# Product-key ring: the masks of GpSimd move to VectorE, which reads the exponential from SBUF

## The chip, the core and the metric

The program runs on one core of a Trainium2 chip. The metric is the device time of one execution in microseconds. Three runs of the kernel before took 5408.9, 5417.75 and 5429.46 us; the median is 5417.75 us. The engines are TensorE (PE), VectorE (DVE), ScalarE (ACT), GpSimd (POOL) and SyncE (SP). Each takes its own instructions in order and waits on semaphores that the others raise.

## The reference, cut to what matters

Two layers run over 8 sequences of 512 tokens with 128 channels. The change lies in the feed-forward part of the second layer, which is computed twice (`peer_a` and `peer_b`). For each token and each of 8 heads it picks the best 16 of 64 keys in two lists, adds every pair, keeps the best 16 sums, and mixes the experts' values of those with softmax weights:

```python
scores_a = jnp.einsum('bthd,hsd->bths', h, keys_a)
scores_b = jnp.einsum('bthd,hsd->bths', h, keys_b)
top_a_s, top_a_i = jax.lax.top_k(scores_a, K)
top_b_s, top_b_i = jax.lax.top_k(scores_b, K)
prod_s = top_a_s[..., :, None] + top_b_s[..., None, :]
...
top_scores, top_pos = jax.lax.top_k(prod_s_flat, K)
...
top_weights = jax.nn.softmax(top_scores, axis=-1)
sel_v = expert_v[top_expert_idx]
weighted_v = jnp.einsum('bthk,bthkd->bthd', top_weights, sel_v)
```

## The kernel before

The kernel gathers nothing. For every token it finds a threshold that lies between the 16th and the 17th best sum. TensorE then forms all 64 x 64 sums with the threshold already taken off, ScalarE takes their exponential, everything below the threshold is set to zero, and a product with the experts' values mixes the rest. A sum at or above the threshold is at or above 0, and its exponential at or above 1.

One call of `sequence` handles a sequence in 128 **slots**. A slot is two heads by 128 sums by 512 tokens, in two banks of PSUM: a 128 x 1024 f32 tile. Slot `s` goes through these instructions:

- TensorE: `sums(s)` (L1721), two bf16 products into the banks `pair_banks(s)`. There are three pairs of banks (`DEPTH = 3`), so slot `s` writes where slot `s - 3` was.
- ScalarE: `exponential` (L1852), from PSUM into the tile `weight`, a ring of eight slots in SBUF.
- A mask, by one of three engines. The letter of the slot in a table says which one, and `masker(p)` reads it. **D**: VectorE compares the sums in PSUM with 0 and multiplies the exponential by the answer, in one instruction (L1608). **P**: GpSimd compares the exponential with 1 into the tile `mask` (L1686), and multiplies by it (L1689). **A**: ScalarE first writes a large value for each sum below 0 into the tile `below` (L1867), TensorE takes it off the sums (`lower`, L1728), and only then comes the exponential, a slot later than in the order of the others.
- TensorE: `mix(q)` (L1743), once for two slots, four f32 products with 32 columns of the experts' values. It is issued six slots behind the sums (`MIX_LAG = 6`) and waits for all masks of its two slots.

`sums(p)` waits until the banks of slot `p - 3` are free: for a P slot until its exponential is done, for a D slot until VectorE's mask is done, for an A slot until its late exponential is done.

```python
if p >= DEPTH:
    before = p - DEPTH + 1
    who = masker(p - DEPTH)
```

Beside its own 128 slots a sequence prepares the next one (`ahead`) and finishes the one before (`behind`). The preparation from slot 21 on (`FIRST_TILE`) is the **selection**: four tiles of 128 tokens, one every 24 slots. VectorE takes the best eight of the lists (L1485, L1530), strikes them out (L1490), and takes the next eight, at fixed slots of a tile; GpSimd adds the candidate pairs (L1673); VectorE picks among them (L1535, L1485, L1490). At slot 125 it makes the threshold (`find_offset`). The output norm of the sequence before (L129, L1595, L1601) comes in the first ten slots. All of this stands in each engine's order after the mask of its slot. The letters come from `MASKERS_BUSY` in slots 21 to 118, from `MASKERS` in the others, and from `MASKERS_LAST` in the last sequence, which has no selection.

A stage calls `sequence` without slots once, then seven times with slots and selection (six of them in a loop), once without selection, and once for the last output norm.

## Time and profile before

| what | us |
|---|---|
| median of three runs | 5417.75 |
| the profiled execution | 5401.13 |
| its span, first to last instruction | 5399.1 |
| TensorE busy | 4655.3 (86%) |
| ScalarE busy | 3552.8 (66%) |
| VectorE busy | 3428.1 (63%) |
| GpSimd busy | 2567.5 (48%) |

The shares are means over stages with different limits. The two `peer` stages cover about 1540 to 3090 us and 3840 to 5390 us of the span. A group of the page has, after its bar, the busy time of all its instructions and the mean of one in ns, and then the idle time of the engine just ahead of them with what ended it. A timeline row has the start, the length, the engine, the line, and in brackets the wait ahead of it.

### The profile page before, as it was taken

Reading aid. Unit: us, or ns where it says so; the run is one execution under the profiler, and the core shown is the slowest. Engines: PE = TensorE matmul, PEld = TensorE weight load, DVE = VectorE, ACT = ScalarE, POOL = GpSimd, SP = SyncE. Lnnn points to the kernel's source line nnn. Section 1 sums busy time; section 2 is a strip of 40 time slices with the busy share of each in tenths; the row PEclk is TensorE's granted clock in tenths of the full one; section 3 lists DMA queues with packets and bytes.
Section 4 is the critical chain, followed back from the end, with each engine's and each line's share of the span. In section 5 each row is a group of like instructions: output and inputs, shape, how many; then the busy total and the mean of one; then the engine's idle time right before and its main releaser. Section 6 shows DMA issues by size and latency. Waiting matters only on the chain. (4 is left out here: it accounts for less than half of the span.)

```text
span 5399.1 us, 78929 instructions
## 1 busy us (share of the span) xinstructions
PE 4655.3 (86%) x26284; PEld 1789.5 (33%) x26548; DVE 3428.1 (63%) x11708; ACT 3552.8 (66%) x5403; POOL 2567.5 (48%) x1706
## 2 busy tenths in 40 slices
PE   5889999997858888888988799999588888889887
PEld 3545555554522222222222144444222222222221
DVE  4756666665666766676767733333577766767677
ACT  2246666663229888888988733333298888889887
POOL 1143345541118558656856410000185586567564
PEclk9989999998979999999999978878699999999999
DMA  2000000000000000000000000000000000000000
GB/s 56 0 5 1 1 1 1 1 1 1 0 1 1 1 1 1 1 1 1 1 1 1 1 1 1 1 1 1 1 1 1 1 1 1 1 1 1 1 1 16
DMA packets 19121, 15.45 MB, mean 3 GB/s; under 512 B 6864, under 2 KB 17040, under 8 KB 18704
## 3 DMA queue, kind: packets, MB, share of 16 engines
q1 hardware_dynamic: 14160, 7.45, 0.5%
q8 instruction: 227, 3.72, 0.3%
q10 hardware_dynamic: 4544, 2.73, 0.2%
q14 instruction: 190, 1.56, 0.1%
HBM read 8.08 MB, written 2.10 MB: 2 GB/s over the span
## 5 line engine op out<-in xcount | busy, mean ns | idle before, releaser
L1852 ACT ACTIVATE peer_a_weight<-psum 128x1024 f32<-128x1024 f32 x1024 | 993.5, 1033 | 129.6 <-PE psum L1721 124.2
L1852 ACT ACTIVATE peer_b_weight<-psum 128x1024 f32<-128x1024 f32 x1024 | 993.6, 1033 | 128.0 <-PE psum L1721 122.6
L1608 DVE SCALAR_TENSOR_TENSOR peer_a_weight<-psum,peer_a_weight 128x1024 f32<-128x1024 f32 x574 | 688.9, 1218 | 389.6 <-ACT peer_a_weight L1852 387.5
L1608 DVE SCALAR_TENSOR_TENSOR peer_b_weight<-psum,peer_b_weight 128x1024 f32<-128x1024 f32 x574 | 688.8, 1218 | 388.5 <-ACT peer_b_weight L1852 386.3
L1721 PE MATMUL psum<-peer_a_split_t,table 128*128 128x512 bf16 x1923 | 565.9, 390 | 119.8 <-DVE peer_a_weight L1608 56.5
L1721 PE MATMUL psum<-peer_b_split_t,table 128*128 128x512 bf16 x1923 | 567.2, 390 | 117.9 <-DVE peer_b_weight L1608 54.9
L1686 POOL TENSOR_SCALAR peer_b_mask<-peer_b_weight 128x1024 bf16<-128x1024 f32 x184 | 509.2, 2768 | 167.4 <-ACT peer_b_weight L1852 157.3
L1686 POOL TENSOR_SCALAR peer_a_mask<-peer_a_weight 128x1024 bf16<-128x1024 f32 x184 | 509.2, 2767 | 167.3 <-ACT peer_a_weight L1852 157.2
L1743 PE MATMUL psum<-peer_a_weight,w_expert 128*32 128x512 f32 x4096 | 549.6, 612 | 10.0 <-DVE peer_a_weight L1608 9.3
L1743 PE MATMUL psum<-peer_b_weight,w_expert 128*32 128x512 f32 x4096 | 548.8, 611 | 10.0 <-DVE peer_b_weight L1608 9.3
L944 ACT ACTIVATE att_probs<-psum,att_neg_max 128x128 f32<-128x128 f32 (+3 forms) x512 | 270.9, 529 | 331.0 <-DVE att_neg_max L690 330.3
L1266 ACT ACTIVATE lat_probs_t<-psum 128x256 f32<-128x256 f32 (+3 forms) x512 | 196.1, 438 | 440.8 <-PE psum L1195 440.8
L690 DVE TENSOR_REDUCE att_neg_max<-psum 128x1 f32<-128x128 f32 (+3 forms) x512 | 249.5, 487 | 349.6 <-PE psum L875 347.4
L1085 DVE TENSOR_REDUCE lat_neg_max<-psum 128x2 f32<-128x256 f32 (+3 forms) x256 | 198.9, 818 | 426.9 <-PE psum L1172 426.9
L1689 POOL TENSOR_TENSOR peer_b_weight<-peer_b_weight,peer_b_mask 128x1024 f32<-128x1024 f32 x184 | 393.1, 2137 | 15.3
L1689 POOL TENSOR_TENSOR peer_a_weight<-peer_a_weight,peer_a_mask 128x1024 f32<-128x1024 f32 x184 | 393.1, 2137 | 15.3
L873 PE MATMUL psum<-att_xn_t,att_query_t 128*128 128x128 f32 (+3 forms) x1024 | 387.2, 460 | 3.5 <-ACT att_query_t L923 3.3
L1721 PEld LDWEIGHTS psum<-peer_a_split_t,table 128*128 128x128 bf16 x2048 | 154.9, 99 | 668.1 <-issue 237.8
L1721 PEld LDWEIGHTS psum<-peer_b_split_t,table 128*128 128x128 bf16 x2048 | 155.2, 99 | 666.5 <-issue 236.8
L1867 ACT ACTIVATE peer_b_below<-psum 128x1024 bf16<-128x1024 f32 x266 | 273.2, 1027 | 39.9 <-PE psum L1721 38.1
L1867 ACT ACTIVATE peer_a_below<-psum 128x1024 bf16<-128x1024 f32 x266 | 273.2, 1027 | 39.9 <-PE psum L1721 38.1
L1185 PE MATMUL psum<-lat_masked,lat_key_t 32*128 32x512 f32 (+3 forms) x1024 | 246.8, 574 | 16.9 <-ACT lat_probs_t L1266 16.1
(390 smaller groups left out, 7408.7 us busy)
## 6 DMA issues: line engine op xcount, KB each, us to landing
out<-x_all SPq DMA_DIRECT2D x1, 2048.0 KB, 8.7
w_V<-in_V ACTq DMA_DIRECT2D x1, 512.0 KB, 9.0
w_att_Wv<-in_att_Wv ACTq DMA_DIRECT2D x1, 512.0 KB, 7.5
w_K<-in_K SPq DMA_DIRECT2D x1, 512.0 KB, 7.2
w_keys_diag<-in_keys_diag ACTq DMA_DIRECT2D x1, 512.0 KB, 7.8
w_att_Wo<-in_att_Wo SPq DMA_DIRECT2D x1, 512.0 KB, 10.5
wq_t<-in_att_Wq_t ACTq DMA_DIRECT2D x1, 512.0 KB, 10.4
w_expert<-in_expert SPq DMA_DIRECT2D x1, 512.0 KB, 8.7
```

Of the source, the lines that this page charges most:

```text
L690: nc.vector.reduce_max(neg_max[:, s % RING:s % RING + 1], banks[SCORES[s % DEPTH]][:, 0:width(s)], AX_X, negate=True).then_inc(max_ready, 1)
L873: nc.tensor.matmul(bank[:, 0:width(s)], query_t[:, h % 2, i * P:(i + 1) * P], key_t[:, lane, 0:width(s)], start=True, stop=False)
L944: nc.scalar.activation(probs[:, s % RING, 0:width(s)], banks[SCORES[s % DEPTH]][:, 0:width(s)], ACT.Exp, bias=neg_max[:, s % RING:s % RING ...
L1085: nc.vector.reduce_max(neg_max[:, quad % 2, i, 2 * pair:2 * pair + 2], psum[:, 2 * pair:2 * pair + 2, 0:(i + 1) * P], AX_X, negate=True).t ...
L1185: nc.tensor.matmul(banks[TURNED_SCORES[v % DEPTH]][:, 0:(TILES - j) * P], key_t[rows, seq % 2, j * P:(j + 1) * P], masked[rows, quad % MAS ...
L1608: nc.vector.scalar_tensor_tensor(e, pair_banks(s), 0.0, e, ALU.is_ge, ALU.mult).then_inc(dve_weight, 1)
L1686: nc.gpsimd.tensor_scalar(mask[:], e, 1.0, None, ALU.is_ge).then_inc(pool_mask, 1)
L1689: nc.gpsimd.tensor_tensor(e, e, mask[:], ALU.mult).then_inc(pool_weight, 1)
L1721: last = nc.tensor.matmul(pair_banks(p)[:, k, :], w["table"][:, h + k, c, :], split_t[:, h + k, :], start=True, stop=True)
L1743: last = nc.tensor.matmul(banks[MIX_BANK][32 * k:32 * (k + 1), :], w["expert"][:, c, :], weight[:, p % RING, k % 2, :], start=(c == 0), st ...
L1852: nc.scalar.activation(weight[:, p % RING, :, :], pair_banks(p), ACT.Exp).then_inc(ready, 1)
L1867: nc.scalar.activation(below[:, nth % 2, :, :], pair_banks(s), ACT.Relu, scale=-STEEP).then_inc(below_ready, 1)
```

## The change

Three things change. The tables no longer hold a P, and the A slots are four of sixteen in slots 21 to 118 and none elsewhere. VectorE's mask compares the exponential in SBUF with 1 where it compared the sums in PSUM with 0; it reads the same tile twice and writes it in place. And `sums` waits for the exponential of slot `p - 3`, and no longer for VectorE's mask of it. The lines of `after` below line 1720 stand one lower than those of `before`.

```diff
-MASKERS = "DADDDADD"
-MASKERS_BUSY = "PADAPDADPADDPDAD"
-MASKERS_LAST = "DDPDDDDD"
+MASKERS = "DDDDDDDD"
+MASKERS_BUSY = "DDADDDDADDADDDAD"
+MASKERS_LAST = "DDDDDDDD"
...
-                            nc.vector.scalar_tensor_tensor(e, pair_banks(s), 0.0, e, ALU.is_ge,
+                            nc.vector.scalar_tensor_tensor(e, e, 1.0, e, ALU.is_ge,
                                                            ALU.mult).then_inc(dve_weight, 1)
...
                             who = masker(p - DEPTH)
-                            if who == "P":
+                            if who == "A":
+                                pe.wait_ge(act_weight, masked_by(who, before))
+                            else:
                                 pe.wait_ge(expo_ready, before - masked_by("A", before))
-                            else:
-                                pe.wait_ge(dve_weight if who == "D" else act_weight,
-                                           masked_by(who, before))
```

On VectorE, at the start of the first selection of the first sequence with slots: `peer_a_gate_exp` is the last step before the selection, MAX and MATCH_REPLACE take the best of a list, and SCALAR_TENSOR_TENSOR is the mask.

```order
 L1627 RECIPROCAL peer_a_next_gate<-peer_a_gate_exp 128x32
+L1608 SCALAR_TENSOR_TENSOR peer_a_weight<-peer_a_weight 128x1024
 L1485 MAX peer_a_top<-psum 128x8 x8
-L1608 SCALAR_TENSOR_TENSOR peer_a_weight<-psum,peer_a_weight 128x1024
+L1608 SCALAR_TENSOR_TENSOR peer_a_weight<-peer_a_weight 128x1024
 L1490 MATCH_REPLACE peer_a_rest<-peer_a_top,psum 128x64 x8
-L1608 SCALAR_TENSOR_TENSOR peer_a_weight<-psum,peer_a_weight 128x1024
+L1608 SCALAR_TENSOR_TENSOR peer_a_weight<-peer_a_weight 128x1024
 L1530 MAX peer_a_top<-peer_a_rest 128x8 x8
-L1608 SCALAR_TENSOR_TENSOR peer_a_weight<-psum,peer_a_weight 128x1024 x3
+L1608 SCALAR_TENSOR_TENSOR peer_a_weight<-peer_a_weight 128x1024 x4
```

The selection keeps its slots; more masks stand between its steps, and the mask has no source in PSUM any more.

On TensorE, in the same sequence, after the key scores of the first tile's second half (`w_keys_diag`); the sums read `table`, the lowering reads `peer_a_below`, the mixing reads `w_expert`. Before:

```order
L1755 MATMUL psum<-w_keys_diag,peer_a_h_t 128x512 [waits peer_a_scores_used]
L1721 MATMUL psum<-peer_a_split_t,table 128x512 [waits peer_a_expo_ready]
L1721 MATMUL psum<-peer_a_split_t,table 128x512
L1728 MATMUL psum<-peer_a_below,w_minus_ident_bf 128x512 [waits peer_a_below_ready]
L1728 MATMUL psum<-peer_a_below,w_minus_ident_bf 128x512
L1743 MATMUL psum<-peer_a_weight,w_expert 32x512 [waits peer_a_act_weight,peer_a_pool_weight,peer_a_dve_weight]
L1743 MATMUL psum<-peer_a_weight,w_expert 32x512 x3
L1721 MATMUL psum<-peer_a_split_t,table 128x512 [waits peer_a_dve_weight]
```

After the change the same place reads:

```order
L1754 MATMUL psum<-w_keys_diag,peer_a_h_t 128x512 [waits peer_a_scores_used]
L1720 MATMUL psum<-peer_a_split_t,table 128x512 [waits peer_a_expo_ready]
L1720 MATMUL psum<-peer_a_split_t,table 128x512
L1742 MATMUL psum<-peer_a_weight,w_expert 32x512 [waits peer_a_act_weight,peer_a_dve_weight]
L1742 MATMUL psum<-peer_a_weight,w_expert 32x512 x3
L1720 MATMUL psum<-peer_a_split_t,table 128x512 [waits peer_a_expo_ready]
```

The sums wait for the exponential (`expo_ready`) and not for VectorE (`dve_weight`); the mixing waits for VectorE and no longer for GpSimd (`pool_weight`).

## Rows read from the trace of the kernel before

**Rows 1.** The page's costliest groups, those of the first peer stage.

```profile
L1852 ACT ACTIVATE peer_a_weight<-psum 128x1024 f32<-128x1024 f32 x1024 | 993.5, 1033 | 129.6 <-PE psum L1721 124.2
...
L1608 DVE SCALAR_TENSOR_TENSOR peer_a_weight<-psum,peer_a_weight 128x1024 f32<-128x1024 f32 x574 | 688.9, 1218 | 389.6 <-ACT peer_a_weight L1852 387.5
...
L1686 POOL TENSOR_SCALAR peer_a_mask<-peer_a_weight 128x1024 bf16<-128x1024 f32 x184 | 509.2, 2767 | 167.3 <-ACT peer_a_weight L1852 157.2
...
L1689 POOL TENSOR_TENSOR peer_a_weight<-peer_a_weight,peer_a_mask 128x1024 f32<-128x1024 f32 x184 | 393.1, 2137 | 15.3
```

**Rows 2.** Stretch, us, busy PE, PEld, DVE, ACT, POOL; then L1608 alone.

```profile
1779.10:1959.40 180.30, 158.72 (x862) 40.20 (x876) 131.79 (x504) 161.22 (x177) 128.84 (x80) 0.98 0.00 1
1816.96:1949.22 132.26, 118.48 (x644) 28.08 (x652) 91.17 (x408) 122.11 (x131) 125.61 (x77) 1.00 0.00 1
...
1779.10:1959.40 180.30, 79.82 (x66) 0.98 0.00 1
```

**Rows 3.** GpSimd's timeline in one sequence: start us, length, idle before.

```profile
1808.90 1.16 POOL L1698 TENSOR_TENSOR peer_a_xn<-peer_a_h_tok,peer_a_split 128x512 f32<-128x512 f32 x1 [21.81 <-ACT peer_a_split L1900]
1816.96 2.77 POOL L1686 TENSOR_SCALAR peer_a_mask<-peer_a_weight 128x1024 bf16<-128x1024 f32 x1 [6.90 <-ACT peer_a_weight L1852]
...
1838.38 0.70 POOL L1673 TENSOR_TENSOR peer_a_cand<-peer_a_top 128x128 f32<-128x128 f32 x2
...
1843.99 1.17 POOL L1673 TENSOR_TENSOR peer_a_cand<-peer_a_top 128x40 f32<-128x40 f32 x5
...
1947.08 2.13 POOL L1689 TENSOR_TENSOR peer_a_weight<-peer_a_weight,peer_a_mask 128x1024 f32<-128x1024 f32 x1
```

**Rows 4.** ScalarE's timeline of the same sequence and the next one's first exponential.

```profile
1778.13 1.02 ACT L1852 ACTIVATE peer_a_weight<-psum 128x1024 f32<-128x1024 f32 x1 [1.78 <-PE psum L1721]
...
1948.22 1.02 ACT L1867 ACTIVATE peer_a_below<-psum 128x1024 bf16<-128x1024 f32 x1
...
1953.29 1.02 ACT L1867 ACTIVATE peer_a_below<-psum 128x1024 bf16<-128x1024 f32 x1
...
1970.12 1.02 ACT L1852 ACTIVATE peer_a_weight<-psum 128x1024 f32<-128x1024 f32 x1 [5.70 <-PE psum L1721]
```

**Rows 5.** VectorE's timeline: last masks of that sequence; last sequence.

```profile
1957.04 2.34 DVE L1608 SCALAR_TENSOR_TENSOR peer_a_weight<-psum,peer_a_weight 128x1024 f32<-128x1024 f32 x2
...
2945.05 8.00 DVE L1608 SCALAR_TENSOR_TENSOR peer_a_weight<-psum,peer_a_weight 128x1024 f32<-128x1024 f32 x7
2953.85 8.22 DVE L1608 SCALAR_TENSOR_TENSOR peer_a_weight<-psum,peer_a_weight 128x1024 f32<-128x1024 f32 x7 [0.81 <-ACT peer_a_weight L1852]
2962.89 8.22 DVE L1608 SCALAR_TENSOR_TENSOR peer_a_weight<-psum,peer_a_weight 128x1024 f32<-128x1024 f32 x7 [0.81 <-ACT peer_a_weight L1852]
```

**Rows 6.** TensorE's timeline, four sums, a mixing quad.

```profile
1841.89 1.04 PE L1721 MATMUL psum<-peer_a_split_t,table 128*128 128x512 bf16 x4
1842.85 1.06 PE L1743 MATMUL psum<-peer_a_weight,w_expert 128*32 128x512 f32 x8
```

**Rows 7.** Groups by form, VectorE, around the latent stage.

```profile
L1112 DVE TENSOR_TENSOR x_all<-x_all,lat_y 128x128 f32<-128x128 f32 x31 | 9.0, 292 | 1.1
L1105 DVE TENSOR_TENSOR lat_y<-psum,lat_inverse 128x128 f32<-128x128 f32 x31 | 9.0, 292 | 1.1
```

**Rows 8.** Timelines of GpSimd and VectorE where L1535 meets GpSimd masks.

```profile
1845.12 2.77 POOL L1686 TENSOR_SCALAR peer_a_mask<-peer_a_weight 128x1024 bf16<-128x1024 f32 x1
...
1877.79 2.77 POOL L1686 TENSOR_SCALAR peer_a_mask<-peer_a_weight 128x1024 bf16<-128x1024 f32 x1
...
1845.75 0.43 DVE L1535 TENSOR_TENSOR peer_a_edge<-peer_a_cand 128x8 f32<-128x8 f32 x1
...
1878.87 0.16 DVE L1535 TENSOR_TENSOR peer_a_edge<-peer_a_cand 128x8 f32<-128x8 f32 x1
```

**Rows 9.** Line L1601, durations in ns, min/median/max.

```profile
L1601 DVE SCALAR_TENSOR_TENSOR x_all<-peer_a_mixed,x_all x32: 278/284/935, 1795.1 to 3091.5; 128x128 f32 x24, 128x128 f32<-128x128 f32 x8
```

## Prediction

> **What bounds the kernel now.** I read the page's groups first. In a peer stage ScalarE's exponential, VectorE's mask, and GpSimd's two-step mask carry most of the time, and every one of these engines has idle time ahead of its masks [rows 1]. So the average names no bound, and I went to the stretches and timelines of one sequence (the second of the first peer stage; the loop's others repeat it). From the first exponential at 1778.13 to the end of its last mask (1957.04 + 2.34 = 1959.38) it takes 181.25 us [rows 4, 5]. From 1816.96 to 1949.21 GpSimd masks 24 slots, and is busy 125.61 of 132.26 us: it is the engine that sets the pace there, with VectorE busy 91.17, ScalarE 122.11 and TensorE 118.48 [rows 2, 3]. The masks reach from slot 24 to slot 116, so the pace is 132.26 / 92 = 1.44 us a slot. The granted clock reads 1.00, the upper level, so the clock is not in question.
>
> The last sequence is another case: it has no selection and no ScalarE masks. Seven VectorE masks take 8.00 us back to back, one mask each (8.00 - 1.22) / 6 = 1.13 us from start to start, and eight slots take 2962.89 - 2953.85 = 9.04 us, again 1.13 a slot [rows 5, 1].
>
> **The change, part by part.** *GpSimd's masks go.* By the table of letters a sequence that selects for the next had 66 D, 38 A and 24 P slots and now has 104, 24 and none. There are 7 such sequences in each of two stages, 14. GpSimd's pair of instructions is 2.77 + 2.14 = 4.9 us a slot [rows 1], 24 x 4.9 = 118 us a sequence, and the bound named above disappears. Left to GpSimd: four tiles of candidates at 0.70 + 1.17 us, and two subtractions of 1.16 us, 9.8 us in all [rows 3].
>
> *VectorE takes over.* Late next is VectorE. It was busy 131.79 us between 1779.10 and 1959.40, of which its 66 masks were 79.82 [rows 2]; the other 52.0 us (selection, norms, offset) stay. With 104 masks at a pitch of 1.13 us it has 117.5 + 52.0 = 169.5 us, and it starts one exponential (1.02 us) late: 170.5 us if it never waits. Against 181.25 that is 10.7 us less.
>
> *The mask reads SBUF twice in place of PSUM and SBUF.* The trace has no mask of that form. The nearest rows are two products of 128 columns, one from PSUM and SBUF, one from SBUF alone, both 292 ns [rows 7]: I take 0. Bounds: 62 ns less or more on each of 104 masks, 6 us either way, would be five per cent of a mask, more than these rows leave room for; half of that, 3 us a sequence, goes into the range.
> The Trainium skill, "VectorE: DVE Perf Modes", in the section on the TRN2 errata, tabulates a fixed cost 62 cycles smaller for an SBUF source than for a PSUM source; by it the masks would be about 65 ns shorter, an estimate, and the sum some 7 us a sequence lower. The two equal rows speak against it, and I give it a place only in the faster rival.
>
> *Two SBUF inputs against GpSimd.* A mask now reads two SBUF inputs while GpSimd works. L1535 is an instruction of that kind: begun 0.63 us after a GpSimd mask it took 0.43 us, begun 1.08 us after one it took 0.16 [rows 8]. L1601, with two SBUF inputs as well, reads 284 ns in the middle and 935 at most [rows 9]. So a GpSimd instruction of 2.77 us holds VectorE off during about its first 1.0 us, a third and more. A third of the 9.8 us left to GpSimd is 3.3 us a sequence; the bounds are 0 and the whole 9.8.
> The Trainium skill, "SBUF — State Buffer", section "Who interferes with whom", has a VectorE instruction with two SBUF inputs contend with a GpSimd instruction that reads SBUF, as an exclusive lock for the whole instruction. Read that way the price is 9.8 and not 3.3; L1535's 0.43 us, done 1.7 us before the GpSimd mask ended, does not agree with the whole instruction. It is one of the rivals.
>
> *The bank is freed by the exponential.* A sums pair waited for the VectorE mask three slots back; now it waits for the exponential alone. The mixing quad still needs its masks, and it stands six slots behind the sums, so TensorE and ScalarE can run six slots ahead of VectorE. That is what could keep VectorE fed. TensorE needs 1842.85 - 1841.89 = 0.96 us for two slots' sums and 1.06 for their mixing quad, 1.0 a slot [rows 6], without the lowering. With one A slot in four, ScalarE's two masks at 1948.22 and 1953.29 are four slots apart: 1.27 us a slot for the pair of engines [rows 4], an upper figure, since D slots still held banks. VectorE's mean is 170.5 / 128 = 1.33. But it is uneven: where no selection stands, 12 masks in 16 slots need only 0.75 x 1.13 = 0.85 us a slot. Some 12 such slots follow one another in a tile of 24; the lead then falls by 12 x (1.27 - 0.85) = 5.0 us, out of 6 x 0.85 = 5.1 us, of which a mixing quad, a sums pair and an exponential (1.06 + 0.5 + 1.02) are needed to refill it. So up to 2 us a tile can be uncovered, 8 us a sequence; nothing if the lead is refilled in time. I take the middle, 4 us, since neither end has a row that is nearer.
>
> *Fewer A slots.* 14 fewer a sequence take 14 ScalarE masks of 1.02 us [rows 4] and their lowering off engines that were not last: 0 by itself, and it is what brings the pair's pace under VectorE's.
>
> *The last sequences.* 16 GpSimd slots each become VectorE's. Eight masks at 1.13 are 9.04 us, what eight slots take now [rows 5]: 0, within 2 us for two of them.
>
> Sum: 170.5 + 3.3 + 4 = 177.8 against 181.25, 3.4 us less; times 14 is 48 us. The profiled execution took 5401.13 us for a span of 5399.1; it becomes 5353. The median of the runs shown, 5417.75, is 16.6 above that execution, and I place the forecast there: 5370 us.
>
> **The rivals.** *Faster: VectorE never waits.* GpSimd's rest hides in selection, and the lead holds: 10.7 x 14 = 150 us, 5268. For it: six slots of lead, and GpSimd idle most of the time. Against it: twelve light slots in a row, and one such end is needed in both unknown terms. A cheaper mask would do the same. Chance 0.2.
>
> *No change: TensorE and ScalarE do not reach 1.27.* An A slot has two passes of ScalarE with TensorE between them, and this chain stays though the banks come free earlier. If the pair kept today's 1.44 us a slot, the time would stay, 5418. Against it: 1.27 is read where GpSimd no longer masks. Chance 0.18.
>
> *Slower: GpSimd keeps VectorE off for whole instructions.* Place: the candidates of each tile and the two subtractions, while VectorE is the bound. Price 9.8 in place of 3.3: 170.5 + 9.8 + 4 = 184.3, 3.1 us more, times 14 is 43: 5461. If the waits are 8 as well, 188.3, or 99 us more: 5517. It decides from the point where the two terms pass 10.7. Chance 0.2.
>
> That the masks do not move is excluded by the order of instructions.
>
> **How the numbers follow.** The forecast has the remaining 0.42; its own range is 5310 to 5415. About half a per cent, 27 us, is what a measurement of this kernel can tell from no change. Of the forecast 0.33 lies more than that below 5418 and 0.09 within; the faster rival adds 0.2, the unchanged case 0.16 within and 0.02 on the sides, the slower one 0.03 within and 0.17 above. So faster 0.53, same 0.28, slower 0.19. The range that leaves out about 2 in 10 goes from 5285, which takes in most of the faster rival, to 5460.
>
> **What would show it.** Right: VectorE busy over 95% from the first to the last mask of a selecting sequence, 176 to 179 us; its masks still 1.22 us; TensorE waiting for L1608 before the mixing quads, no longer before the sums; GpSimd's candidates longer than 0.70 and 1.17 us or L1608's maximum above 1.3. The step on reading SBUF falls if a lone mask is not 1.22; the step on contention if L1608's mean rises by more than 0.07; the step on the lead if VectorE idles more than 8 us a sequence, or waits for candidates at L1535. The whole falls if a selecting sequence takes over 181.

## The result, and the profile after

The changed kernel takes 5469.99 us (median of four runs; 5467.46 to 5471.08). The kernel before has a median of 5414.05 us over four runs, so the ratio is 1.0098, with a 95% interval of [1.0082, 1.0113]: one per cent slower. The forecast was 5370, and 5470 lies above the range. The profiled execution took 5467.46 us for a span of 5465.7.

The page of the changed kernel: busy time of the engines, then four groups of the first peer stage, which answer to those in [rows 1].

```profile
PE 4595.4 (84%) x25904; PEld 1808.1 (33%) x26156; DVE 4030.0 (74%) x12272; ACT 3385.1 (62%) x5207; POOL 1307.3 (24%) x970
...
L1851 ACT ACTIVATE peer_a_weight<-psum 128x1024 f32<-128x1024 f32 x1024 | 994.0, 1030 | 161.0 <-PE psum L1720 158.2
...
L1608 DVE SCALAR_TENSOR_TENSOR peer_a_weight<-peer_a_weight 128x1024 f32<-128x1024 f32 x856 | 1001.6, 1219 | 94.6 <-ACT peer_a_weight L1851 94.2
...
L1742 PE MATMUL psum<-peer_a_weight,w_expert 128*32 128x512 f32 x4096 | 567.0, 627 | 76.9 <-DVE peer_a_weight L1608 66.7
...
L1673 POOL TENSOR_TENSOR peer_a_cand<-peer_a_top 128x64 f32<-128x64 f32 (+5 forms) x224 | 274.4, 1259 | 682.3 <-DVE peer_a_top L1530 682.3
```

GpSimd's masks are gone and VectorE has 856 masks where it had 574. A mask takes 1219 ns as it took 1218. VectorE's idle time ahead of its masks fell from 389.6 to 94.6 us, and TensorE now waits for VectorE ahead of the mixing (L1742). One group grew that has the same work as before: GpSimd's candidates (L1673), 1259 ns each in place of 295.

The same sequence as in [rows 2] (second of the first stage), from its first to its last mask: us, busy PE, PEld, DVE, ACT, POOL, then granted clock; the second line is L1608 alone.

```profile
1780.36:1961.26 180.90, 151.33 (x834) 39.25 (x848) 173.06 (x542) 149.44 (x162) 49.17 (x32) 0.97 0.00 1
...
1780.36:1961.26 180.90, 122.26 (x104) 0.97 0.00 1
```

VectorE is busy 173.06 of 180.90 us, 96%: it is the bound, as forecast. But the sequence isn't shorter than it was (180.2 from first to last mask).

Where the 66.6 us between the two spans are, from the first and last masks of all sequences:

| stretch | before | after | more |
|---|---|---|---|
| 14 selecting sequences, first to last mask | 2510.3 | 2535.4 | 25.1 |
| 14 boundaries: last mask to the next sequence's first (first stage: 75.9, 91.3) | 151.4 | 184.3 | 32.9 |
| the two last sequences | 302.0 | 300.8 | -1.2 |
| between the stages (the latent stage, same code) | 815.9 | 826.1 | 10.3 |
| head and tail of the program | 1619.5 | 1619.0 | -0.5 |

So the larger part isn't in the masks' own stretch but between two sequences, where no line was changed. The last row but one can't be put down to the change. Kernels below with the same code there took 816 to 842 us for it, and its length goes with the time that TensorE's clock spends at its lower level there: 369 us before, 393 in the changed kernel, 427 in the longest. The profiled execution of the kernel before is also 13 us faster than its median. The medians differ by 55.9 us, and the first three rows together by 56.8.

The boundary of that sequence in the kernel before, TensorE's timeline and then VectorE's (start, length, line, in brackets the wait ahead):

```profile
1955.33 2.78 PE L1743 MATMUL psum<-peer_a_weight,w_expert 128*32 128x512 f32 x24
1959.44 1.06 PE L1743 MATMUL psum<-peer_a_weight,w_expert 128*32 128x512 f32 x8 [1.32 <-DVE peer_a_weight L1608]
1960.43 0.66 PE L1826 MATMUL psum<-w_ident,peer_a_mixed 128*128 128x128 f32 x4
1960.92 1.95 PE L1839 MATMUL psum<-w_ident_bf,peer_a_split 128*128 128x128 bf16 x32
...
1961.13 0.26 DVE L1636 RECIPROCAL peer_a_factor<-psum 128x16 f32<-128x16 f32 x1 [1.75 <-PE psum L1826]
...
1962.91 0.69 DVE L1650 COPY peer_a_split_t<-psum 128x1024 bf16<-128x1024 bf16 x1 [0.86 <-PE psum L1839]
```

And in the changed kernel:

```profile
1954.32 1.06 PE L1742 MATMUL psum<-peer_a_weight,w_expert 128*32 128x512 f32 x8 [2.09 <-DVE peer_a_weight L1608]
1956.59 1.93 PE L1742 MATMUL psum<-peer_a_weight,w_expert 128*32 128x512 f32 x8 [1.21 <-DVE peer_a_weight L1608]
1961.32 1.93 PE L1742 MATMUL psum<-peer_a_weight,w_expert 128*32 128x512 f32 x8 [2.79 <-DVE peer_a_weight L1608]
1963.18 1.12 PE L1825 MATMUL psum<-w_ident,peer_a_mixed 128*128 128x128 f32 x4
1964.09 2.92 PE L1838 MATMUL psum<-w_ident_bf,peer_a_split 128*128 128x128 bf16 x32
...
1964.34 0.26 DVE L1636 RECIPROCAL peer_a_factor<-psum 128x16 f32<-128x16 f32 x1 [3.07 <-PE psum L1825]
...
1967.05 0.69 DVE L1650 COPY peer_a_split_t<-psum 128x1024 bf16<-128x1024 bf16 x1 [1.79 <-PE psum L1838]
```

The same instructions take nearly twice as long: the last mixing quad 1.93 us in place of 1.06, the turn 1.12 in place of 0.66, the 32 transposes 2.92 in place of 1.95. VectorE waits 3.07 - 1.75 = 1.3 us more at L1636 and 1.79 - 0.86 = 0.9 more at L1650, together 2.25 us; the boundary grew by 14.17 - 11.79 = 2.4. The granted clock of the boundary (us, busy PE, then clock as the column after POOL), before and after:

```profile
1959.40:1971.20 11.80, 5.63 (x55) 4.14 (x57) 2.43 (x9) 4.51 (x6) 0.00 (x0) 0.87 0.02 6
```
```profile
1961.30:1975.50 14.20, 7.93 (x55) 5.57 (x57) 2.46 (x9) 4.55 (x6) 0.00 (x0) 0.62 0.02 5
```

TensorE's clock has two levels, 1.2 and 2.4 GHz; 0.62 of full speed means that most of the boundary ran on the lower. What TensorE did before the clock fell is in the first two rows of the changed kernel. It had caught up with VectorE: it waited 2.09 us for a mask, did one mixing quad (a slot pair's products, L1742) in 1.06 us and waited 1.21 us, and the next quad already took 1.93. Before, it came to the end with three quads to do back to back (2.78 us) and one wait of 1.32 us, and the last quad still took 1.06.

### The profile page after: what moved, and what is told of

It is laid out like the page before. It is cut to its first block and busy times, and to the rows that moved or that the text cites. A ratio compares the mean times of both kernels' runs of the same rounds, so it can differ in the third digit from the quotient of the medians.

```text
span 5465.7 us, 76949 instructions
## 1 busy us (share of the span) xinstructions
PE 4595.4 (84%) x25904; PEld 1808.1 (33%) x26156; DVE 4030.0 (74%) x12272; ACT 3385.1 (62%) x5207; POOL 1307.3 (24%) x970
## 5 line engine op out<-in xcount | busy, mean ns | idle before, releaser
L1608 DVE SCALAR_TENSOR_TENSOR peer_b_weight<-peer_b_weight 128x1024 f32<-128x1024 f32 x856 | 1001.7, 1218 | 97.9 <-ACT peer_b_weight L1851 97.5
L1608 DVE SCALAR_TENSOR_TENSOR peer_a_weight<-peer_a_weight 128x1024 f32<-128x1024 f32 x856 | 1001.6, 1219 | 94.6 <-ACT peer_a_weight L1851 94.2
L1742 PE MATMUL psum<-peer_b_weight,w_expert 128*32 128x512 f32 x4096 | 568.8, 628 | 75.8 <-DVE peer_b_weight L1608 65.6
L1742 PE MATMUL psum<-peer_a_weight,w_expert 128*32 128x512 f32 x4096 | 567.0, 627 | 76.9 <-DVE peer_a_weight L1608 66.7
L1720 PE MATMUL psum<-peer_b_split_t,table 128*128 128x512 bf16 x1922 | 532.6, 388 | 74.9 <-issue 48.1
L1720 PE MATMUL psum<-peer_a_split_t,table 128*128 128x512 bf16 x1922 | 532.7, 389 | 73.4 <-issue 46.9
L1673 POOL TENSOR_TENSOR peer_b_cand<-peer_b_top 128x64 f32<-128x64 f32 (+5 forms) x224 | 274.4, 1259 | 684.0 <-DVE peer_b_top L1530 684.0
L1673 POOL TENSOR_TENSOR peer_a_cand<-peer_a_top 128x64 f32<-128x64 f32 (+5 forms) x224 | 274.4, 1259 | 682.3 <-DVE peer_a_top L1530 682.3
L672 DVE TENSOR_SCALAR att_probs<-att_probs,att_inverse 128x128 f32<-128x128 f32 (+3 forms) x512 | 243.7, 476 | 18.2
L814 PE MATMUL psum<-w_ident,att_probs 128*128 128x128 f32 x1280 | 226.8, 275 | 2.7 <-ACT att_probs_t L931 1.4
L931 ACT COPY att_probs_t<-psum 128x128 f32<-128x128 f32 (+3 forms) x512 | 217.7, 425 | 12.4 <-PE psum L814 12.3
L873 PEld LDWEIGHTS psum<-att_xn_t,att_query_t 128*128 128x128 f32 x1024 | 159.0, 190 | 130.6 <-issue 86.1
```

Source lines behind the costliest of these rows:

```text
L672: nc.vector.tensor_scalar(row, row, inverse[:, k], None, ALU.mult).then_inc(probs_ready, 1)
L814: last = nc.tensor.transpose(banks[TURNED[s % 2]][:, j * P:(j + 1) * P], probs[:, s % RING, j * P:(j + 1) * P], w["ident"])
L873: nc.tensor.matmul(bank[:, 0:width(s)], query_t[:, h % 2, i * P:(i + 1) * P], key_t[:, lane, 0:width(s)], start=True, stop=False)
L931: nc.scalar.copy(probs_t[:, first:first + (i + 1) * 3 * P] .rearrange("p (j b) -> p j b", b=3 * P)[:, :, 0:P], banks[TURNED[s % 2]][:, 0:w ...
L1608: nc.vector.scalar_tensor_tensor(e, e, 1.0, e, ALU.is_ge, ALU.mult).then_inc(dve_weight, 1)
L1673: last = nc.gpsimd.tensor_tensor(out, a[:, :, i:i + same].unsqueeze(3).broadcast_to(dims), b[:, :, 0:n].unsqueeze(2).broadcast_to(dims), A ...
```

## The experiments

Letters are counted over a selecting sequence of 128 slots: the kernel before has 66 D, 38 A and 24 P, the changed one 104 D and 24 A. "The new form" is the mask from SBUF with the early release of the banks, "the old form" the mask from PSUM that holds them. All ratios are against the kernel before, timed beside.

### The new form with the letters of the kernel before

```diff
-MASKERS = "DDDDDDDD"
-MASKERS_BUSY = "DDADDDDADDADDDAD"
-MASKERS_LAST = "DDDDDDDD"
+MASKERS = "DADDDADD"
+MASKERS_BUSY = "PADAPDADPADDPDAD"
+MASKERS_LAST = "DDPDDDDD"
```

> The new mask form and the earlier release of the banks, with the letters of before (66 D, 38 A, 24 P). Theory 1 (VectorE's own sum is the bound after the change; with GpSimd's candidates it is GpSimd that is kept waiting, not VectorE): VectorE is no bound here, but GpSimd's 24 masks of two instructions now wait for VectorE's masks like the candidates do (1.26 us each after, 0.29 before); with about 0.6 to 1 us more on each of 48 instructions a sequence takes 30 to 45 us longer, over 5750 us in all. Rival 2 (no contention to speak of, the form is neutral, all of the loss is the letters): GpSimd keeps its pace of 4.9 us a mask, and the time is 5390 to 5420. Rival 3 (VectorE is the one that pays for contention): L1608's mean rises above 1.35 us, time 5450 to 5600.

Measured: 5708.41 us, 1.0533 [1.0512, 1.0553]. The form does cost, 42 us less than the first theory's least and 108 us more than the third's most. The mean of a mask rises to 1.58 us, which only the third theory had (above 1.35), and GpSimd's instructions get longer too, as the first had it. The windows of its second sequence, whole and L1608 alone, and two stretches of VectorE's and GpSimd's timelines:

```profile
1800.60:1994.92 194.32, 158.29 (x861) 41.77 (x876) 157.58 (x504) 161.54 (x176) 151.39 (x80) 0.98 0.00 1
...
1800.60:1994.92 194.32, 102.96 (x66) 0.98 0.00 1
```
```profile
1870.00 2.12 POOL L1689 TENSOR_TENSOR peer_a_weight<-peer_a_weight,peer_a_mask 128x1024 f32<-128x1024 f32 x1
1870.16 3.05 DVE L1608 SCALAR_TENSOR_TENSOR peer_a_weight<-peer_a_weight 128x1024 f32<-128x1024 f32 x1
1872.29 3.55 POOL L1686 TENSOR_SCALAR peer_a_mask<-peer_a_weight 128x1024 bf16<-128x1024 f32 x1 [0.16 <-POOL peer_a_weight L1689]
...
1884.56 2.77 POOL L1686 TENSOR_SCALAR peer_a_mask<-peer_a_weight 128x1024 bf16<-128x1024 f32 x1 [0.16 <-POOL peer_a_weight L1689]
1885.11 1.56 DVE L1608 SCALAR_TENSOR_TENSOR peer_a_weight<-peer_a_weight 128x1024 f32<-128x1024 f32 x1
```

Against [rows 2], VectorE's 66 masks rose from 79.82 to 102.96 us and GpSimd from 128.84 to 151.39, 23 us each, and the sequence by 14. The first three rows show how. The mask began 0.16 us after L1689, and ended 1870.16 + 3.05 - (1870.00 + 2.12) = 1.09 us after L1689's end: it did its work when GpSimd had let go. The L1686 that began inside the mask took 3.55 us and not 2.77, and ended 2.63 us after the mask. So a mask holds GpSimd to its end, and L1689, which has two inputs in SBUF, holds the mask to its end. L1686 in front, with one input, doesn't: the mask at 1885.11 began 0.55 us into it and ended 0.66 us before it. A mask held by L1689 ends 1.09 us after being let in; by that figure this one was let in at 1885.58, about 1.0 us into L1686 (an estimate). The form costs much where GpSimd has long instructions beside it, and the changed kernel needs both parts of the edit.

### The old form with the new letters

(against the changed kernel)

```diff
-                            nc.vector.scalar_tensor_tensor(e, e, 1.0, e, ALU.is_ge,
+                            nc.vector.scalar_tensor_tensor(e, pair_banks(s), 0.0, e, ALU.is_ge,
...
-                            if who == "A":
-                                pe.wait_ge(act_weight, masked_by(who, before))
-                            else:
+                            if who == "P":
                                 pe.wait_ge(expo_ready, before - masked_by("A", before))
+                            else:
+                                pe.wait_ge(dve_weight if who == "D" else act_weight,
+                                           masked_by(who, before))
```

> The letters of after with the mask form and the bank release of before: VectorE reads the sums in PSUM, sums wait for its mask. Theory 1 (VectorE's sum is the bound, contention costs it under 1 us a sequence): at least as slow as after, since VectorE has the same 104 masks and ScalarE and TensorE can run only three slots ahead; 5480 to 5650, VectorE idle more than 8 us a sequence. Rival 2 (the form is what costs, by contention with GpSimd): GpSimd's candidates fall back to 0.70 and 1.17 us a tile, and the time is below after by 3 to 7 us a sequence, 5370 to 5430.

Measured: 5628.53 us, 1.0382 [1.0355, 1.041]. Its second sequence, and two rows of its waits (who waited for whom: us in total, times, longest):

```profile
1797.99:1992.15 194.16, 154.60 (x837) 38.34 (x850) 173.20 (x542) 151.20 (x162) 11.58 (x32) 0.97 0.00 1
```
```profile
PEld psum L1721 <- DVE peer_a_weight L1608: 62.9, 63, 3.5
...
DVE peer_a_weight L1608 <- ACT peer_a_weight L1852: 23.0, 28, 3.1
```

VectorE is busy 173.20 us here and 173.06 in the changed kernel: the source of the mask and its contention with GpSimd cost VectorE nothing. GpSimd is busy 11.58 us here and 49.17 there: of the two, it is the one that pays. The old form is 194.16 - 180.90 = 13.3 us slower in this sequence because the sums wait for masks, and VectorE in turn for exponentials. The early release is worth that much with these letters.

### One candidate block of seven

Of the seven blocks of candidates that GpSimd adds for a tile, only the last is made; the six others stay at zero, and the selection picks among those, so the kernel computes other values.

```diff
-                        for n in ROW_LENS[2 * nth:2 * nth + 2]:
+                        for n in [m for m in ROW_LENS[2 * nth:2 * nth + 2] if m == ROW_LENS[-1]]:
...
+                nc.gpsimd.memset(cand[:], 0.0)
```

> After, but GpSimd adds only the last of the seven blocks of candidate pairs in each tile; the other six are left out (a zeroed tile stands in their place), so the selection runs on other values at the same cost on VectorE. Theory 1 (contention falls on GpSimd; VectorE loses under 1 us a sequence): 5455 to 5472. Rival (VectorE loses 3 to 10 us a sequence to GpSimd's reads): 5330 to 5430.

Measured: 5455.52 us, 1.0066 [1.0044, 1.0089]; the second sequence takes 180.8 us from first to last mask. All durations of the line in this kernel, and below it in the changed one (ns, min/median/max):

```profile
L1673 POOL TENSOR_TENSOR peer_a_cand<-peer_a_top x32: 306/5752/6890, 1538.3 to 2906.1; 128x64 f32<-128x64 f32 x32
```
```profile
L1673 POOL TENSOR_TENSOR peer_a_cand<-peer_a_top x224: 233/304/7000, 1537.9 to 2924.2; 128x64 f32<-128x64 f32 x32, 128x128 f32<-128x128 f32 x16, 128x40 f32<-128x40 f32 x16, 128x24 f32<-128x24 f32 x16
```

Six sevenths of the candidate instructions gone change the sequence by 0.1 us, and the fourteen by 8.7 us together, 0.6 each. What is left still takes 5.75 us in the middle. In the changed kernel the first candidate of a tile, 0.42 us long without masks beside it, takes 4.7 to 7.0 us: it is held until VectorE's row of masks breaks off. Of the six others two take about 1.3 us, one mask's hold, and four about 0.3.

The candidates' contention is real, and little waits for it: in the second sequence of the changed kernel VectorE waits 0.6 us for them in all. The run leaves GpSimd's subtraction (L1698) as it was, and there something does wait. Without masks beside it the subtraction takes 1.16 us; in the changed kernel it is held to 6.3 to 7.9. The fourth sequence of the first stage:

```profile
2196.86 7.51 POOL L1698 TENSOR_TENSOR peer_a_xn<-peer_a_h_tok,peer_a_split 128x512 f32<-128x512 f32 x1 [17.16 <-ACT peer_a_split L1899]
2204.40 0.62 ACT L1902 CAST peer_a_split<-peer_a_xn 128x512 bf16<-128x512 f32 x1 [1.43 <-POOL peer_a_xn L1698]
2206.92 1.04 PE L1720 MATMUL psum<-peer_a_split_t,table 128*128 128x512 bf16 x4 [1.86 <-ACT peer_a_weight L1851]
2209.71 1.94 PE L1742 MATMUL psum<-peer_a_weight,w_expert 128*32 128x512 f32 x8
2215.87 1.22 DVE L1608 SCALAR_TENSOR_TENSOR peer_a_weight<-peer_a_weight 128x1024 f32<-128x1024 f32 x1 [1.24 <-ACT peer_a_weight L1851]
```

ScalarE waits for the subtraction, TensorE for ScalarE; then a quad takes 1.94 us, at the clock's lower level, and VectorE waits 1.24 us for an exponential. Of the twelve selecting sequences behind the first of a stage five have this fall of the clock, about 38 us after their first mask, and these take 182.6 to 182.8 us; the seven others take 180.9 to 181.2. (The first of each stage, which finishes no sequence before it, has the fall too, at 31 us, and takes 176.8; in the kernel of this section it has the same hold of 7.86 us, no such fall, and takes 175.5.) The subtraction is held for 6.65 us or more in the five and for 6.62 or less in the seven. No run takes the subtraction away, so that it is the cause is read from the rows and not tested.

### A deeper ring

```diff
-        RING = 8
+        RING = 10
...
-        MIX_LAG = 6
+        MIX_LAG = 8
```

> After, with ten slots in the ring of exponentials and the mixing eight slots behind the sums, so that TensorE and ScalarE may run eight slots ahead of VectorE, not six. Theory 1 (the 7.8 us that VectorE idles in a sequence is the lead running out where no selection stands): idle falls to 2 to 4 us, 4 to 6 us a sequence less, 5385 to 5420, less what the longer backlog at the end takes back (up to 1 us a sequence). Rival (the lead is bounded elsewhere, by the key scores of a tile's second half, which wait for VectorE's step six slots back): VectorE's idle time stays, 5455 to 5485.

Measured: 5465.36 us, 1.0089 [1.0072, 1.0106]. In its second sequence VectorE's wait for exponentials is what it was in the changed kernel (9.4 us in 12 waits):

```profile
DVE peer_a_weight L1608 <- ACT peer_a_weight L1851: 9.7, 12, 2.7
```

Two more slots of lead bring nothing, as the rival had it. Where VectorE runs dry it isn't the ring that held TensorE and ScalarE back. In the changed kernel, VectorE's dry stretch, and a few slots on ScalarE where the next tile's begins:

```profile
1839.08 1.28 DVE L1608 SCALAR_TENSOR_TENSOR peer_a_weight<-peer_a_weight 128x1024 f32<-128x1024 f32 x1 [0.34 <-ACT peer_a_weight L1851]
1840.91 1.30 DVE L1608 SCALAR_TENSOR_TENSOR peer_a_weight<-peer_a_weight 128x1024 f32<-128x1024 f32 x1 [0.56 <-ACT peer_a_weight L1851]
1843.25 2.36 DVE L1608 SCALAR_TENSOR_TENSOR peer_a_weight<-peer_a_weight 128x1024 f32<-128x1024 f32 x2 [1.04 <-ACT peer_a_weight L1851]
...
1866.34 1.02 ACT L1866 ACTIVATE peer_a_below<-psum 128x1024 bf16<-128x1024 f32 x1
...
1869.60 1.94 ACT L1851 ACTIVATE peer_a_weight<-psum 128x1024 f32<-128x1024 f32 x2 [0.40 <-PE psum L1720]
1871.56 1.02 ACT L1866 ACTIVATE peer_a_below<-psum 128x1024 bf16<-128x1024 f32 x1
```

ScalarE's two masks are 5.22 us apart for four slots, 1.305 a slot, and in each four it waits 0.40 us for sums. TensorE and ScalarE wait for each other there and not for VectorE, so that is the pace of the pair by itself. The rival's cause isn't in these rows: the key scores (L1754, at 1843.52 in this sequence) begin without a wait; they take 1.13 us of TensorE, and ScalarE then waits 0.98 us for sums.

### Products that keep TensorE busy at the end

Six bf16 products into a bank that nobody reads stand ahead of each of the last three mixing quads of a selecting sequence.

```diff
+                            if ahead:
+                                for k in range(6):
+                                    nc.tensor.matmul(banks[SIDE_BANK], w["table"][:, 0, k, :],
+                                                     split_t[:, 0, :], start=True, stop=True)
```

> After, with six bf16 products of 512 columns into an unused bank ahead of each of the last three mixing quads of a selecting sequence, where TensorE waits for VectorE's backlog. Nothing else changes, the products are thrown away. Theory 1 (the boundary between sequences is 2.2 us longer because TensorE's clock falls to its lower level while it waits at the end, so that a mixing quad takes 1.93 us for 1.06): the quads return to about 1.06, boundaries 1 to 2 us shorter, 5440 to 5457. Rival (the boundary is longer because two quads instead of one are left when the last mask ends, whatever the clock): 5465 to 5490, the products adding up to 1 us where they stand in the way.

Measured: 5454.03 us, 1.0068 [1.0052, 1.0085]. TensorE at the end of its second sequence:

```profile
1959.90 1.06 PE L1742 MATMUL psum<-peer_a_weight,w_expert 128*32 128x512 f32 x8
1960.90 1.47 PE L1822 MATMUL psum<-peer_a_split_t,table 128*128 128x512 bf16 x6
1964.51 1.06 PE L1742 MATMUL psum<-peer_a_weight,w_expert 128*32 128x512 f32 x8 [2.14 <-DVE peer_a_weight L1608]
1965.51 0.85 PE L1829 MATMUL psum<-w_ident,peer_a_mixed 128*128 128x128 f32 x4
1966.15 3.43 PE L1842 MATMUL psum<-w_ident_bf,peer_a_split 128*128 128x128 bf16 x32
```

With the same masks in the same time (181.2 or 182.7 us a sequence, as in the changed kernel) the last quad takes 1.06 us again. The seven boundaries of the first stage fall from 91.3 to 83.8 us; before they were 75.9. So half of what the boundaries lost comes back by adding work. The other half doesn't: a wait of 2.14 us is left, and the clock now falls a little later, in the transposes (3.43 us). One boundary of 11.8 us, without the fall, is as short as before. By the traces the two peer stages are 16.9 us shorter than in the changed kernel, and the medians differ by 16.0.

### ScalarE masks at the end alone

Two slots of the tail, 121 and 125, become A.

```diff
+MASKERS_TAIL = "DADDDADD"
...
-                pattern = MASKERS_LAST if not ahead else MASKERS_BUSY if busy else MASKERS
+                pattern = MASKERS_LAST if not ahead else MASKERS_BUSY if busy else MASKERS_TAIL if p >= LAST_TILE_END else MASKERS
```

> After, with two A slots in the last nine slots of a selecting sequence alone (slots 121 and 125), none in the first 21. Theory 1 (VectorE's sum): two masks of 1.17 us less a sequence, 33 us, 5430 to 5440. Theory 2 (beside it the backlog at the end costs TensorE's clock, 2.2 us a sequence): 5400 to 5430. Rival (the head's slots are what VectorE is late in, and the end only shows it): 5450 to 5470.

Measured: 5429.17 us, 1.0024 [1.0014, 1.0035]. The full sequences fall to 178.6 to 180.7 us and the first stage's boundaries from 91.3 to 85.7. Two masks fewer are 2 x 1.18 x 14 = 33 us, and 40.8 us were won: by the traces 29.0 in the sequences and 11.1 in the boundaries, the two parts that the second theory had. The boundary still isn't that of before: here too the last quad comes after a wait (3.65 us) and takes 1.94.

### ScalarE masks outside the selection

```diff
-MASKERS = "DDDDDDDD"
+MASKERS = "DADDDADD"
```

> After, but outside the selection two slots of eight are A again (7 a sequence). Theory 1 (VectorE's sum sets the length of a sequence): 7 masks fewer at 1.17 us are 8.2 us a sequence, 14 times 115 us, and less backlog at the end: 5330 to 5370, faster than before. Rival 2 (only the backlog at the end and TensorE's clock in it cost, 2.4 us a sequence): 5430 to 5445. Rival 3 (TensorE and ScalarE with their A slots set the pace): 5470 or above.

Measured: 5385.9 us, 0.9936 [0.9916, 0.9956]: less gain than the 5330 to 5370 expected, but faster than before. Seven slots go from VectorE to ScalarE, and a full sequence falls from 181 to 183 us to 175.3 to 176.2. VectorE is busy 164.71 of 175.27 us in the second, 8.35 less than in the changed kernel for seven masks fewer; but it idles 10.56 us in place of 7.84, so the sequence gains 5.6. The boundary stays long (13.2 us), since VectorE is still the last to end: TensorE waits 3.66 us ahead of the last quad.

### Five ScalarE masks in sixteen

```diff
-MASKERS = "DDDDDDDD"
-MASKERS_BUSY = "DDADDDDADDADDDAD"
+MASKERS = "DADDDADD"
+MASKERS_BUSY = "DADADDADDADDDDAD"
```

(against the changed kernel)

These are the kernel before's own letters with every P turned into D: 90 D and 38 A.

> The kernel with two A of eight outside the selection, and five A of sixteen inside (no P): 38 A as before, 90 D. Theory 1 (VectorE's sum is the bound until the pair of TensorE and ScalarE takes over): VectorE has about 14 masks fewer than after, 156 to 158 us busy; the pair needs about 1.32 us a slot in the selection and 1.27 outside, 167 to 170 us; a sequence takes 168 to 173 us from first to last mask, 5275 to 5350. Rival (the pair already bounds with 4 A of 16): no gain over the kernel with two A of eight outside, 5375 to 5430.

Measured: 5318.12 us, 0.982 [0.9803, 0.9836]. This beats both kernels, as the first theory had it. Its second sequence, and TensorE's last quad there:

```profile
1775.42:1948.08 172.66, 158.18 (x880) 40.79 (x878) 157.61 (x528) 160.21 (x176) 30.00 (x32) 1.00 0.00 1
```
```profile
1948.14 1.07 PE L1742 MATMUL psum<-peer_a_weight,w_expert 128*32 128x512 f32 x8 [1.57 <-DVE peer_a_weight L1608]
```

TensorE, VectorE and ScalarE are each busy 158 to 160 of 172.66 us. No one is far behind at the end: the last quad takes 1.07 us after a wait of 1.57, and the boundary is 11.8, as before (first stage 76.1 against 75.9).

### Six ScalarE masks in sixteen

```diff
-MASKERS_BUSY = "DADADDADDADDDDAD"
+MASKERS_BUSY = "DADADDADDADADDAD"
```

(against the kernel of the last section: 84 D, 44 A)

> The letters of the run with 38 A slots a sequence, with one more A among sixteen while the selection runs: 44 A, 84 D, no P. With 38 A, VectorE, ScalarE and TensorE were each busy some 158 to 160 us of a 172.7 us sequence. Theory 1 (the three are in balance there, and an A slot costs ScalarE and TensorE more than it saves VectorE): six A slots more bring ScalarE some 6 us, so 173 to 179 us a sequence and 5320 to 5410 us. Rival 2 (VectorE still sets the time with 38 A): six masks of 1.18 us fewer, about 166 us a sequence, 5220 to 5290 us.

Measured: 5391.71 us, 0.9977 [0.9962, 0.9991], 74 us slower than five of sixteen. The second sequence:

```profile
1782.11:1959.98 177.87, 158.38 (x873) 41.17 (x888) 151.23 (x522) 165.61 (x182) 24.29 (x32) 1.00 0.00 1
```

VectorE has 6 us less to do and the sequence takes 5 us more. ScalarE, 165.61 busy, is now the most loaded. Of the tables tried, five of sixteen is the fastest: over 24, 26, 31, 38 and 44 A slots the new form takes 5470, 5429, 5386, 5318 and 5392 us.

### The old form with the letters of five in sixteen

```diff
-MASKERS_BUSY = "PADAPDADPADDPDAD"
-MASKERS_LAST = "DDPDDDDD"
+MASKERS_BUSY = "DADADDADDADDDDAD"
+MASKERS_LAST = "DDDDDDDD"
```

(against the kernel before)

> The letters of the run with 38 A slots (no P) with the mask and the release of the kernel before: VectorE reads the sums in PSUM, and the banks wait for its masks. With 104 D slots the early release was worth 13 us a sequence. Theory 1 (the release matters whenever VectorE has a backlog): VectorE's busy time falls to 157 us and the waits for banks stay near 20 us, so 176 to 184 us a sequence and 5370 to 5490 us. Rival 2 (the letters alone bring the gain, since with 90 D slots VectorE hardly holds a bank for long): 5310 to 5345 us.

Measured: 5498.07 us, 1.0164 [1.0147, 1.0181], 8 us over the upper end of the first theory. The waits of its second sequence (185.7 us):

```profile
PEld psum L1721 <- DVE peer_a_weight L1608: 35.9, 44, 2.9
...
DVE peer_a_weight L1608 <- ACT peer_a_weight L1852: 30.2, 33, 2.7
```

The waits for banks are 35.9 us where the theory had about 20. The letters alone lose 1.6%; with the new form they win 1.8%. All three pairs side by side, in us; the kernel before took 5410 to 5415 beside each:

| letters | old form | new form |
|---|---|---|
| 66 D, 38 A, 24 P | 5415 (before) | 5708 |
| 104 D, 24 A | 5629 | 5470 (the change) |
| 90 D, 38 A | 5498 | 5318 |

Without GpSimd's masks the new form is worth 159 and 180 us; with them it costs 293.

## Why the prediction was wrong, step by step

**GpSimd's masks go, and with them the bound: right.** GpSimd is busy 49.17 us in this sequence in place of 128.84, most of it held by masks. Others wait little for it: here VectorE 0.6 us in all, at L1535, and ScalarE 0.2, at L1902; in other sequences ScalarE up to 1.8.

**VectorE's sum: the first step that failed, by its size.** The prediction's 169.5 us busy (104 masks at 1.13, 52.0 of other work) came out as 173.06. The forecast gain was 3.4 us a sequence and this error 3.6. The pitch itself holds, among the selection's instructions too:

```profile
1819.05 1.21 DVE L1608 SCALAR_TENSOR_TENSOR peer_a_weight<-peer_a_weight 128x1024 f32<-128x1024 f32 x1
1820.18 1.10 DVE L1530 MAX8 peer_a_top<-peer_a_rest 128x8 f32<-128x64 f32 x8
1821.21 2.33 DVE L1608 SCALAR_TENSOR_TENSOR peer_a_weight<-peer_a_weight 128x1024 f32<-128x1024 f32 x2
```

Instructions that follow one another on VectorE overlap by 0.08 us, whatever their kind. From a mask's start to the next start it is 1.13 us on the mean with another kind behind it (35 masks of this sequence), 1.135 with a mask behind it (55), and 1.24 where nothing follows at once (14). What failed is that the two terms were counted in two ways. The difference 131.79 - 79.82 takes the masks off at their whole length, with the overlaps they share with the selection's instructions; the pitch takes these overlaps off a second time, and takes one off even where nothing follows. Counted from start to start, the masks of the changed kernel take 119.4 us and the rest 53.7, 1.9 and 1.7 more than the two terms. Counted at whole length, as in [rows 2], the masks take 122.26, 1.176 each, and the rest 50.8. [rows 2] had the figure that goes with the 52.0, 79.82 / 66 = 1.21. By it the sum would have been 104 x 1.21 + 52.0 = 177.8 busy, and with the prediction's own 8.3 us beside that 186 us a sequence: slower, not faster. The truth lies below that, since 55 of the 104 masks have a mask directly behind them and 7 of the 66 had, and each such pair shares 0.08 us.

**The form of the mask: right.** 1219 ns from SBUF alone against 1218 from PSUM and SBUF. The 65 ns that the Trainium skill would give by "VectorE: DVE Perf Modes", in the section on the TRN2 errata, aren't in these rows.

**Contention: right that there is some, wrong on who pays, and right on the rule only for the instruction it was read from.** The prediction read from [rows 8] that a GpSimd instruction holds VectorE off for about a third of its length, and charged VectorE 3.3 us a sequence. The new form with the old letters shows that hold again for L1686, the instruction of those rows: about 1.0 of 2.77 us. For GpSimd instructions with two inputs, as the subtractions are, it is the whole length: there masks begun inside L1689 or L1698 ended 1.08 us after it, wherever they began. In the changed kernel VectorE loses next to nothing (1219 ns a mask; 173.06 us busy against 173.20 with the old form), and GpSimd is the one that is held. The Trainium skill says in "SBUF — State Buffer", section "Who interferes with whom", that "Issue order, not op shape, decides who blocks". The mask of 3.05 us agrees with that; the first candidate of a tile was held for up to 7.00 us over several masks of at most 1.31 us, longer than one instruction of the other engine. Others were let in after one mask, also where the next mask followed directly. What decides between the two isn't shown.

**The lead: too small, and by another cause.** VectorE is idle 7.84 us between first and last mask where the prediction had 4. It is 7.8 to 9.6 us in the fourteen selecting sequences, and over the 8 that the prediction named as the end of this step in thirteen of them. The 3.3 us for contention, which VectorE doesn't pay, made up most of the difference here, and that was luck. The lead isn't spent against the ring, as the deeper ring showed; the pair's pace, lowering included, is 1.305 us a slot and not 1.27.

**Fewer A slots: nothing lost by itself, and yet where the gain lay.** The step gave them 0, since ScalarE and TensorE weren't last. That holds, and it is why the choice of letters was wrong: these two then have 22 to 24 us less to do than VectorE. Seven A slots outside the selection are worth 84 us, fourteen 152.

**The end of a sequence: a step that the prediction didn't have.** It ended its sum at the last mask. With VectorE behind, TensorE stands and waits for the last masks, and its clock goes to the lower level for the work that the next sequence waits for: 1.7 to 3.1 us a boundary, 32.9 us in all. That the clock is the cause rests on three observations: the same instructions with the same inputs take 1.93 for 1.06 us; products put into the waits bring the quad back to 1.06 and half of the loss with it; and where VectorE isn't behind (five A in sixteen) the whole loss is gone with no line of the boundary changed. Of the half that the products didn't bring back, the rows show the fall again, later.

**The last sequences: right.** 150.4 us against 151.0.

**The rivals.** The slower rival gave 5461 and 5517, and 5470 lies between; but its mechanism, GpSimd holding VectorE, isn't the cause: VectorE is as busy as with the old form, and with one candidate block in seven the sequence stayed. That its time came near was luck; two other terms gave it. The rival of no change had the pair's pace at fault, which is 3% slower than taken in the rows shown.

**The signs.** Four of those named for being right were seen: VectorE over 95% busy in this sequence, masks of 1.22 us, TensorE waiting for L1608 ahead of the mixing, longer candidates. They say that VectorE became the bound, and they would read the same at any length of the sequence. The sign against the lead, over 8 us idle, was seen in all but this one. The one that spoke of the time was "over 181": from the first exponential (1779.31) to the end of the last mask it is 181.95.

In sum, for this sequence: 177.8 forecast, + 3.6 for VectorE's busy time, + 3.8 for idle time, - 3.3 for contention: 181.9, and behind it 2.4 us that the forecast ended before. Against 181.25 that is 3.1 us lost where 3.4 were to be won; 14 times 3.1 is 43 us. Of the rest up to the 58.0 us of sequences and boundaries, some 7.5 lie in the five sequences that take 182.6 to 182.8 us and not 181.2. There the clock falls once more inside the sequence, behind the held subtraction, a step that the forecast didn't have either.

## What to carry to other kernels

When work moves to the engine that is next in line, count the new instructions and the rest of that engine's work in one way, both from start to start or both at whole length, and follow the sequence past its last instruction: an engine that ends behind the others leaves them waiting, and the work after the wait may run slower. Then share the work anew: the same change with 38 A slots, which leaves the three engines within 3 us of one another, takes 5318 us and not 5470. An edit with two parts can have parts that each lose much alone (1.053 and 1.038) and little together (1.010), so try the parts in pairs.

## What the runs showed of the hardware

- A VectorE mask with two inputs from SBUF held GpSimd's instructions to its end: a comparison of 2.77 us took 3.55. A GpSimd product with two inputs held the mask to its end: 1.22 us became 3.05 behind a product of 2.12. The comparison, with one input, held a mask for about its first 1.0 us only (an estimate from rows 1884.56 and 1885.11).
- Against a row of masks GpSimd can be held for several of them: a candidate of 0.42 us took up to 7.00, a subtraction of 1.16 up to 7.86.
- Instructions that follow one another on VectorE overlapped by 0.08 us, whatever their kind: a mask of 1.22 us was followed after 1.13.
- TensorE's clock fell after waits of 2.09 and 1.21 us for masks with one quad of 1.06 between, and by the end of one wait of 3.66; a quad then took 1.93 in place of 1.06 us.
- The stage between the two peer stages took 816 to 842 us in kernels whose code is the same there, with 369 to 427 us of it at the clock's lower level, and more where it took longer. What decides how much isn't shown.
